# A language-model tower on one Trainium2 chip: three 512-token transposes taken from TensorE to VectorE blocks and an HBM round trip

**Trace summary.** One profiled execution on the slowest core, in us unless ns is written; L12 is line 12 of the kernel. 1 busy time (PEld: TensorE's weight loads), 2 busy tenths in 40 slices (PEclk: granted clock), 3 DMA queues, 4 the chain that ended last, 5 costly groups with the idle time before them and its releaser, 6 DMA issues.

```text
span 152.8 us, 2225 instructions; the slowest of 8 cores (151.9 to 152.8 us)
## 1 busy us (share of the span) xinstructions
PE 135.9 (89%) x792; PEld 116.7 (76%) x792; DVE 117.9 (77%) x202; ACT 83.9 (55%) x162; POOL 90.7 (59%) x104
## 2 busy tenths in 40 slices
PE   0097967988999999999999899999999989999892
PEld 0095965865878899888789688887999989999571
DVE  0156399999799988999999744899999255997932
ACT  3254778198899773489853259353332495005530
POOL 5754799997999951939984603649346085040260
PEclk9999999999999999999999999999999999999999
DMA  5758226601300020000000000000300000030016
GB/s 42 239 123 218 64 76 176 126 14 48 89 2 2 0 73 0 0 0 0 0 4 0 0 0 0 0 4 0 137 0 0 4 0 2 4 137 0 2 55 219
DMA packets 5035, 7.12 MB, mean 47 GB/s; under 512 B 800, under 2 KB 3744, under 8 KB 5024
## 3 DMA queue, kind: packets, MB, share of 16 engines
q1 hardware_dynamic: 4112, 4.86, 11.3%
q0 software_dynamic: 768, 2.11, 5.7%
q10 hardware_dynamic: 144, 0.01, 0.1%
HBM read 4.88 MB, written 2.10 MB: 46 GB/s over the span
## 4 chain that ended last, share of the span: by engine, by line
PE 58%; DVE 17%; DMA 11%; POOL 6%; issue 4%; ACT 3%; SPq 0%; DVEq 0%
DMA rows<-table,ids 5%; DMA h<-ffn_w 5%; DVE u L853 4%; POOL rows L325 4%; PE psT L1301 2%; PE psT L1300 2%; PE psT L1304 2%; PE psU L1207 2%; PE psZ L1404 2%; PE psU L1214 2%; PE psU L1208 2%; PE psO L1404 2%; PE psO L1320 2%; PE psO L1321 2%; PE psO L1322 2%
## 5 line engine op out<-in xcount | busy, mean ns | idle before, releaser
L853 DVE SCALAR_TENSOR_TENSOR u<-psU,smalls,u 128x511 f32<-128x511 f32 (+2 forms) x36 | 25.8, 744 | 2.5 <-ACT u L568 1.9
L373 POOL TENSOR_TENSOR u_lo<-u,u_hi 128x512 fp32r<-128x512 f32 x16 | 21.7, 1363 | 7.4 <-ACT u_hi L575 7.2
L379 POOL TENSOR_TENSOR g_lo<-g,g_hi 128x512 fp32r<-128x512 f32 x12 | 15.8, 1334 | 12.4 <-ACT g_hi L586 12.3
L325 POOL DMA_INDIRECT rows<-table,ids x16 | 17.3, 1081 | 5.4 <-issue 3.7
L575 ACT ACTIVATE u_hi<-u 128x512 fp32r<-128x512 f32 x16 | 10.0, 629 | 12.5 <-DVE u L853 12.2
L568 ACT ACTIVATE u<-psU,smalls 128x512 f32<-128x512 f32 x12 | 9.2, 776 | 6.9 <-PE psU L1214 6.5
L1104 PE MATMUL psZ<-ident 128*128 128x128 f32 x20 | 4.4, 398 | 8.0 <-DMA rows<-table,ids 8.0
L1229 PE MATMUL psZ<-u_hi,dt_hi 128*128 128x512 f32 x24 | 9.8, 406 | 1.2 <-ACT u_hi L575 1.2
L1104 PEld LDWEIGHTS psZ<-ident 128*128 128x128 f32 x20 | 4.0, 303 | 7.9 <-issue 7.9
L538 ACT ACTIVATE n<-rows,nmr,rstd 128x256 f32<-128x256 f32 x14 | 7.4, 590 | 4.6 <-POOL nmr L366 3.5
L1229 PE MATMUL psT<-u_hi,dt_hi 128*128 128x512 f32 x24 | 9.7, 403 | 0.0
(11 more groups left out here) (204 smaller groups left out, 448.6 us busy)
## 6 DMA issues: line engine op xcount, KB each, us to landing
dt_stage<-dt_wT SPq DMA_DIRECT2D x4, 256.0 KB, 3.5
out<-h SPq DMA_DIRECT2D x2, 512.0 KB, 3.2
g<-in_wT SPq DMA_DIRECT2D x2, 384.0 KB, 5.4
ow_stage<-out_wT SPq DMA_DIRECT2D x1, 512.0 KB, 6.5
out<-h SPq DMA_DIRECT2D x2, 256.0 KB, 2.4
rows<-table,ids POOLq DMA_INDIRECT x16, 3.2
h<-ffn_w SPq DMA_DIRECT2D x1, 256.0 KB, 7.3
out<-dt_stage SPq DMA_DIRECT2D x1, 256.0 KB, 2.7
```

The source lines that it names most:

```text
L325: pool.indirect_dma_start(out=rows[:, s, c, :], out_offset=None, in_=table, in_offset=at).then_inc(done, 16)
L373: pool.tensor_tensor(u_lo[:, m, :], u[:, m, :], f32(u_hi[:, m, :]), ALU.subtract).then_inc(u_lo_ready[m], 1)
L379: pool.tensor_tensor(g_lo[:, m, :], g[:, m, :], f32(g_hi[:, m, :]), ALU.subtract).then_inc(g_lo_ready[m], 1)
L853: dve.scalar_tensor_tensor(u[:, m, back:T], u_psum_tile(s, m)[:, 0:T - back], conv_w[:, m, TAPS - 1 - back:TAPS - back], u[:, m, back:T], ...
```

**Starting point.**

- device time, median of 3: 154.51 us (154.46 to 155.98)
- the profiled execution's own time: 154.63 us
- its span on the slowest core: 152.8 us
- busy in the span: TensorE 135.9 us, VectorE 117.9, GpSimd 90.7, ScalarE 83.9
- the chain that ended last, by engine: PE 58%, DVE 17%, DMA 11%, POOL 6%, ACT 3%
- granted TensorE clock: full (2.4 GHz) in all but the last stretch, 0.97 there
- one ScalarE pass that makes a tile of u_hi (L575): 629 ns
- one VectorE pass over 128x1024 float32 that makes xT_lo (L961): 1224 ns
- TensorE idle from 98 us to 124 us: none recorded

**Reference program.**

```python
h = L0_tok_weight[x] * L0_tok_keep_mask[x]
# mixer, on n = layernorm(h)
x_and_res = einsum('bsd,od->bso', n, in_proj_w)        # 256 -> 512 + 256
u, res = x_and_res[..., :512], x_and_res[..., 512:]
u = depthwise_conv(u, conv_w, 4 taps) + conv_b
delta = softplus(einsum('bsd,od->bso', u, dt_proj_w) + dt_proj_b)
gated_u = u * sigmoid(delta)
state = state * 0.9 + gated_u[t] * 0.1                 # for each t
h = h + einsum('bsd,od->bso', states, out_proj_w) + res
# linear layer, on x = layernorm(h)
scales = max(|block of 32|) / 7.5
xd = nearest_on_grid(x / scales) * scales              # weight likewise: wd
h = h + xd @ wd.T + bias
```

**Modification.** Three of the eight-fold transposes leave TensorE: n1 of sequence 3, and xd of sequences 0 and 1. Instead ScalarE writes n1 with its 32-feature blocks in another order (xd inherits that order from n2), VectorE transposes all 32x32 blocks of the 128x1024 tile in one instruction, a DMA writes the result to HBM (512 KB), and four DMAs read it back with the blocks on their right partitions. ScalarE and VectorE then make the two parts from SBUF instead of PSUM. The write of xd stands on ScalarE's queue, the others on SyncE's. Uses are moved in each engine's order: `linear(0)` behind `out_proj(2)`; `dequantise(1)` behind the last convolution and `split_xT(1)` behind the last gates on VectorE; the split of xd of sequence 0 behind the gates of sequence 2; the bias of sequence 1 behind two splits on GpSimd. In the diff blank lines and the declarations of semaphores are left out.

```diff
--- before.py
+++ after.py
@@ -110,6 +111,10 @@
         linear_copy = sb("linear_copy", [P, C, D])
         xT_2, xT_3 = sb("xT_2", [P, KD, T]), sb("xT_3", [P, KD, T])
+        x_blocks, n_blocks, nT = (t[:].rearrange("p a b -> p (a b)") for t in (linear_copy, xT_2, xT_3))
+        xT = sb("xT", [P, C * D])
+        turned_n = nc.dram_tensor("turned_n", (P, C * D), F32, kind="Internal").ap()
+        turned_x = nc.dram_tensor("turned_x", (P, C * D), F32, kind="Internal").ap()
         stats1, stats2 = sb("stats1", [P, C, 6]), sb("stats2", [P, C, 6])
         mv1, mv2 = sb("mv1", [P, C, 2]), sb("mv2", [P, C, 2])
@@ -133,6 +138,13 @@
         fd = xT_3[:, :, 0:D]
+        def to_blocks(n):
+            return n[:].rearrange("p c d -> p (c d)").rearrange("p (q k c j) -> p k q c j", q=QUARTERS, k=KD, c=C)
+        n1_blocks, n2_blocks = to_blocks(n1), to_blocks(n2)
+        xT_by_token = xT[:].rearrange("p (a m i) -> p m a i", a=QUARTERS, i=BLOCK)
+        nT_by_token = nT.rearrange("p (a m i) -> p m a i", a=QUARTERS, i=BLOCK)
         psT, psU, psZ = (psum(name, [P, 2, T]) for name in ("psT", "psU", "psZ"))
         psO = psum("psO", [P, C, D])
@@ -190,6 +204,13 @@
         def f32(ap):
             return ap.bitcast(F32)
+        def flat(ap):
+            return ap.rearrange("p k t -> p (k t)")
+        def by_token(hi_or_lo):
+            return flat(hi_or_lo).rearrange("p (m a i) -> p m a i", a=QUARTERS, i=BLOCK)
         def half_span(half):
             return slice(half * C // 2, (half + 1) * C // 2)
@@ -256,7 +277,7 @@
             return 2 + turn + 1 if s == LAST else turn + 1
         def turned_before(s, turn):
-            return NSEQ - 2 + nth_turn(s, turn) - 1
+            return nth_turn(s, turn) - 1
         def xd_psum(s, turn):
             chunks = turned_chunks(s, turn)
@@ -284,12 +305,35 @@
             sp.dma_start(fw, ffn_w.rearrange("(t p) k -> p t k", p=P)).then_inc(ffn_loaded, 16)
             sp.dma_start(bias[:], ffn_b.partition_broadcast(P)).then_inc(bias_loaded, 16)
+            def load_blocks(to, turned, loaded):
+                for q in range(QUARTERS):
+                    blocks = turned.rearrange("(a j) (q n) -> q j a n", a=QUARTERS, q=QUARTERS)[q]
+                    sp.dma_start(to[q * BLOCK:(q + 1) * BLOCK, :].rearrange("j (a n) -> j a n", a=QUARTERS),
+                                 blocks).then_inc(loaded, 16)
+            def reorder_n():
+                sp.wait_ge(n_turned, 1)
+                sp.dma_start(turned_n, n_blocks).then_inc(n_written, 16)
+                sp.wait_ge(n_written, 16)
+                load_blocks(nT, turned_n, nT_loaded)
+            def reorder_x(s):
+                sp.wait_ge(x_written, 16 * (s + 1))
+                if s > 0:
+                    sp.wait_ge(xT_lo_ready, s)
+                load_blocks(xT, turned_x, xT_loaded)
             def store(s, chunks=slice(0, C)):
                 sp.dma_start(out_rows[s][:, chunks], h2_of(s)[:, chunks]).then_inc(stored[s % 2], 16)
+            reorder_n()
+            reorder_x(0)
             sp.wait_ge(result_ready, 1)
             store(0)
+            reorder_x(1)
             sp.wait_ge(result_ready, 2)
             store(1)
@@ -476,9 +520,9 @@
             split_g(2, 2)
             split_g(2, 3)
-            add_bias(1)
             split_u(3, 0)
             split_u(3, 1)
+            add_bias(1)
             split_u(3, 2)
             split_u(3, 3)
             inverse_root2(2)
@@ -541,6 +585,12 @@
                 act.wait_ge(nmr1_ready, s)
                 if s == 1:
                     act.wait_ge(first_turned, 2)
+                if s == LAST:
+                    for c in range(C):
+                        ins = normalise_chunk(s, c, n1_blocks[:, :, :, c, :],
+                                              h[:, s, c, :].rearrange("p (k q j) -> p k q j", k=KD, q=QUARTERS))
+                    ins.then_inc(n1_ready, 1)
+                    return
                 for c in range(C):
                     normalise_chunk(s, c, n1[:, c, :], h[:, s, c, :]).then_inc(n1_ready if c == C - 1 else n1_chunk, 1)
@@ -555,6 +605,11 @@
                 act.activation(nT_hi[:, 0, :, t], first_psum(part)[:, :, t], ACT.Copy).then_inc(first_nT_hi, 1)
             def split_nT(s):
+                if s == LAST:
+                    act.wait_ge(nT_loaded, QUARTERS * 16)
+                    act.wait_ge(merged[1], s - 1)
+                    act.activation(by_token(nT_hi[:, s % 2]), nT_by_token, ACT.Copy).then_inc(nT_hi_ready, 1)
+                    return
                 act.wait_ge(n1_turned, s)
                 if s > 1:
                     act.wait_ge(merged[1], s - 1)
@@ -603,13 +658,21 @@
                 if s > 0:
                     act.wait_ge(q_ready, s)
                 for c in range(C)[span(part)]:
-                    ins = act.activation(n2[:, c, :], h2_of(s)[:, c, :], ACT.Identity, bias=nmr2[:, c:c + 1],
-                                         scale=rstd2[:, c:c + 1])
+                    to, h2_c = n2[:, c, :], h2_of(s)[:, c, :]
+                    if s < NSEQ - 2:
+                        to = n2_blocks[:, :, :, c, :]
+                        h2_c = h2_c.rearrange("p (k q j) -> p k q j", k=KD, q=QUARTERS)
+                    ins = act.activation(to, h2_c, ACT.Identity, bias=nmr2[:, c:c + 1], scale=rstd2[:, c:c + 1])
                 ins.then_inc(n2_ready, 1)
+            def write_turned(s):
+                act.wait_ge(x_turned, s + 1)
+                act.dma_start(turned_x, x_blocks).then_inc(x_written, 16)
             def split_xT(s):
-                act.wait_ge(xd_turned, s + 1)
-                act.activation(xT_hi[:], psU[:], ACT.Copy).then_inc(xT_hi_ready, 1)
+                act.wait_ge(xT_loaded, QUARTERS * 16 * (s + 1))
+                act.activation(by_token(xT_hi[:]), xT_by_token, ACT.Copy).then_inc(xT_hi_ready, 1)
             def copy_xT(s, turn):
                 t = slice(turned_chunks(s, turn).start * P, turned_chunks(s, turn).stop * P)
@@ -700,32 +763,34 @@
             first_tap(2, 3)
             split_u(2, 2)
             split_u(2, 3)
+            write_turned(0)
             split_nT(3)
-            split_xT(0)
             tanh(2, 0)
             tanh(2, 1)
             split_g(2, 0)
             tanh(2, 2)
+            split_g(2, 1)
+            tanh(2, 3)
+            split_g(2, 2)
+            first_tap(3, 0)
+            split_g(2, 3)
+            split_xT(0)
+            first_tap(3, 1)
             normalise2(1)
-            split_g(2, 1)
-            split_g(2, 2)
-            tanh(2, 3)
-            first_tap(3, 0)
-            first_tap(3, 1)
-            split_g(2, 3)
             split_u(3, 0)
             split_u(3, 1)
             first_tap(3, 2)
             first_tap(3, 3)
+            write_turned(1)
             split_u(3, 2)
             split_u(3, 3)
-            split_xT(1)
             last_tanh(0, 0)
             last_tanh(0, 1)
             last_split_g(0, 0)
             last_tanh(1, 0)
             last_split_g(0, 1)
+            split_xT(1)
             last_tanh(1, 1)
             last_split_g(1, 0)
             last_split_g(1, 1)
@@ -837,8 +902,16 @@
                 dve.tensor_tensor(nT_lo[:, 0, :, t], first_psum(part)[:, :, t], f32(nT_hi[:, 0, :, t]),
                                   ALU.subtract).then_inc(first_nT_lo, 1)
+            def turn_n1():
+                dve.wait_ge(n1_ready, NSEQ)
+                dve.transpose(n_blocks, flat(n1[:])).then_inc(n_turned, 1)
             def split_nT(s):
                 dve.wait_ge(nT_hi_ready, s)
+                if s == LAST:
+                    dve.tensor_tensor(by_token(nT_lo[:, s % 2]), nT_by_token, f32(by_token(nT_hi[:, s % 2])),
+                                      ALU.subtract).then_inc(nT_lo_ready, 1)
+                    return
                 dve.tensor_tensor(nT_lo[:, s % 2], psU[:], f32(nT_hi[:, s % 2]), ALU.subtract).then_inc(nT_lo_ready, 1)
@@ -949,16 +1022,25 @@
             def dequantise(s, part=None):
                 bs = block_span(part)
-                if s > 0:
-                    dve.wait_ge(xd_turned, turned_before(s, 0) if s >= 2 else 1)
+                if s == LAST:
+                    dve.wait_ge(xd_turned, 2)
+                elif s > 0:
+                    dve.wait_ge(x_turned, s)
                 dve.wait_ge(q_ready, nth(s, part))
                 dve.scalar_tensor_tensor(blocks(xd[:, span(part)]), q8[:, bs], 1.0 / TO_F8,
                                          spread(bscale[:, bs]), ALU.mult, ALU.mult).then_inc(xd_ready, 1)
+            def turn_blocks(s):
+                dve.wait_ge(xd_ready, s + 1)
+                if s > 0:
+                    dve.wait_ge(x_written, 16 * s)
+                dve.transpose(x_blocks, flat(xd[:])).then_inc(x_turned, 1)
             def split_xT(s):
                 dve.wait_ge(xT_hi_ready, s + 1)
-                dve.tensor_tensor(xT_lo[:], psU[:], f32(xT_hi[:]), ALU.subtract).then_inc(xT_lo_ready, 1)
```

(50 more changed lines are left out.)

**After the run.** The edit cost 2.1% of the run time.

The changed kernel takes 158.22 us (median of 4, 157.78 to 158.51) against 154.49 us (154.25 to 155.98): 1.021 of before, 95% interval 1.0177 to 1.0244. It is slower, though whether by more than 2% the interval leaves open, and the time lies outside the forecast range.

The account below looks back on a forecast made before the run. The prediction took TensorE to bound the kernel from 98 to 124 us. The first product over all four tiles would end near 119.1, against 119.7, so 154.5 - 0.6 = 153.9 us, range 152.2 to 155.6.

Parts of the forecast that it names:

- TensorE's saving: On TensorE, losing three transposes (2.4 us) and a 0.46 us wait was to save about 2.9 us.
- most of it would be lost at the delta projection's wait for u_lo: TensorE reaches sequence 3's late dt_proj at 115.3 instead of 118.23, but must wait for u_lo, there at 118.3.
- TensorE bounds the stretch: TensorE was said to bound the kernel between 98 and 124 us, with no idle time there.
- ScalarE's order: ScalarE's write of the second turned xd precedes the last two u_hi splits, awaiting dequantise and turn: 112.3 + 1.6 + 1.2 = 115.1.
- The wait ahead of linear(0) lies under the later one: In the middle, linear(0) may lose 1.2 us waiting for xT_lo, but this lies under the later wait for u_lo.
- The end of the last convolution: On VectorE, two 1.2 us turns come ahead, dequantise(1) (1.76 us) leaves, waits absorb some: end at 112.3, from 113.5.
- The tail "stays as it was": The kernel's tail was to stay unchanged.
- The HBM trips fit: Trips of some 3.2 us to write and 4 to 5 to read fit; n1 is wanted about 13 us after normalising.
- the forecast's strongest way to slower: Four loads on one queue land 3 us later, ScalarE stalls before nT_hi, out_proj(2) and convolution start late: 155.8 us.

**Why the prediction was wrong.**

It forecast 153.9 us, a small gain, with a range of 152.2 to 155.6, and the kernel takes 158.2 us, 2.1% more than before. Times "behind the merge" below count from the point where TensorE merges the scanned rows of sequence 1.

The main cause: on this schedule VectorE, with three more passes of 1.2 us and two old ones stretched by GpSimd, became what TensorE waits for. TensorE was spared 3.0 us of transposes and an old wait, and got 1.9 us of waiting for xT_lo ahead of linear(0) and 2.5 us for u_lo ahead of the last sequence's delta projection. 4.4 less 3.0 is 1.4, and the cores without a further delay came out 1.9 us later; part of the other 0.5 lies in the first product behind each wait, which the next follows after 0.20 us instead of 0.12; the rest was not traced. On the slowest core half clock behind the second wait made it 3.3. Moving one GpSimd addition away from VectorE's scale pass, nothing else, brought the kernel from 1.021 to 1.004 of before.

**TensorE's saving: right in size.** 2.9 us was forecast and 3.0 measured (the forecast's own terms, three transposes less 0.2 us of overlap each and a wait of 0.46, add up to 3.0 as well). That most of it would be lost at the delta projection's wait for u_lo was right in the place, but more than all of it went: before the product started 39.0 us behind the merge, now at 40.2. That TensorE bounds the stretch held for the kernel before and not for the changed one.

**ScalarE's order: right in kind and size.** u_hi was said to wait for dequantise and turn of xd, 2.8 us behind the last convolution. They were put at 1.6 and 1.2 us and took 1.22 and 1.25, and with the issue of the write u_hi began 2.8 us behind it.

**The wait ahead of linear(0) lies under the later one: right.** 1.2 us was expected and 1.9 measured. On four cores that ran at half clock behind this wait, so that TensorE came 1.5 us later to the delta projection, the projection still started 40.2 to 40.3 us behind the merge, as on cores at full clock. With linear(0) moved behind the next input projections the time stayed at 1.019, and the wait reappeared ahead of the next merge.

**The end of the last convolution: the first step that failed.** It was put at 112.3 us, 33.1 behind the merge and 1.2 earlier than before, and came at 114.2, 35.3 behind the merge. The sum counted the turns and the leaving of a dequantise pass, and kept every other VectorE pass at its old length without a reason. But the pass for xT_lo went from 1.22 to 2.12 us: it now reads two SBUF tiles while GpSimd makes u_lo; the like pass for nT_lo, also from SBUF, took 1.22 us, begun while GpSimd was idle. That u_lo is what stretched the pass is argued from this, as no run parted the two. And the scale pass went from 0.96 to 2.37 us, as it now meets the bias addition on GpSimd; that was shown by moving the addition. Together that is 2.3 us, and the convolution was 2.2 late. With the bias addition moved away the scale pass took 0.18 us, xT_lo kept its 2.1, and on two cores at full clock the convolution ended 33.1 us behind the merge, the forecast's place. That its place came out to the tenth is partly luck, since the scale pass fell below its old length by about what xT_lo had grown. The kernel then took 155.9 us, and those two cores ran 0.3 us faster than before, where the prediction had summed up 0.6. The move took 1.7 of the 2.1 percentage points away, the half clock behind the second wait among them.

The Trainium skill, SBUF — State Buffer, section "SBUF: two separate sides", says that VectorE and GpSimd share a pair of ports which one instruction holds whole, and that a VectorE operation in a two-port mode or with two SBUF inputs needs it. This trace agrees: the scale pass began 0.06 us behind the addition and ended at 105.06 us, the addition at 105.03 us. By that page the two should have been priced when the addition was moved.

**The tail "stays as it was": failed.** From the start of the late delta projection to TensorE's end the cores took 31.8 us before, 32.3 to 32.5 now where it holds no spell at half clock, and 33.9 on the slowest core. The prediction gave TensorE's waits no cost but their own length. On six of eight cores the granted clock fell to 1.2 GHz behind one of the two waits. Behind the first it was absorbed by the second. Behind the second it wasn't: products of 256 columns came 0.21 us apart instead of 0.12, and the slowest core finished 1.4 us later than cores without it. With the bias addition moved, five of eight cores still lost their clock behind the first wait, and one of them with no other delay paid 0.7 us for it; with that wait filled by useless products too, none did. The two clocks are what the Trainium skill, TensorE: Matmul & The Clock Gate, section "Part 1: The HAM clock gate (the "warmup" mystery)", gives; the stretches read 0.50 and 1.00.

**The HBM trips fit: half right.** The write of n1 took 2.6 us where 3.2 was forecast, and the last of its loads was there 7.1 to 8.8 us after the write was issued, by core; 7.2 to 8.2 was forecast, though no measured time stood behind the 4 to 5 us for reading. It wasn't the first bound: with n1 back on TensorE the kernel took 158.9 us and both waits stayed, so late loads of n1, the forecast's strongest way to slower, are not the main loss. But it is the next. When ScalarE's write was moved behind u_hi, the u_lo wait vanished on all cores and the kernel still took 1.015 of before, as the last tanh stood behind the landing of xd. And in the run with both waits filled n1 landed 2 us later on one core than on another, which put 1.5 us on it; since the metric is the slowest core, that counts.

Open: what the half clock is worth in the whole time. Filling the waits of the changed kernel gave 1.013 with an interval from 1.006 to 1.0206, which overlaps that without the filling. And no variant is shown to beat the kernel before: with the bias addition moved and the first wait filled it took 1.002 of before, interval 0.9984 to 1.0053.

**What to carry to other kernels.**

When work moves off the bounding engine, walk the wait chain of the engines that get it, and price each pass beside what the neighbours run at that moment: a VectorE pass from SBUF under a GpSimd pass can take as long as the latter (2.37 us beside 2.40 here). In a fixed order a DMA issue that waits for another engine holds everything behind it; put it behind what the bounding engine needs next, then look at once for the second bound. And count a new wait on TensorE at more than its length, for the clock may be half for a while behind it.

**What was not expected of the hardware.**

- A VectorE pass over 128x32 float32 took 2.37 us under a GpSimd addition of 128x1024, 0.18 us without it.
- TensorE waits of 1.9 to 2.3 us were followed by some 3 us at 1.2 GHz on some cores and not on others, with the same program.
- Which of two passes is stretched went either way when both started together. This is VectorE's xT_lo (128x1024) and GpSimd's g_lo in the tail of the changed kernel. On core 0 they are recorded 0.02 us apart, and xT_lo took 2.37 us; on core 2 they are 0.01 us apart, and xT_lo took 1.22 us and the g_lo pass 2.38 instead of 1.28.
- The same four 128 KB loads landed early enough for ScalarE to wait 2.4 us on one core and 4.5 us on another of the same execution.
